# Front part of two attention layers: projections split on TensorE and ScalarE, first head's maxima between the mixes, turned values' home, rows of maxima by DMA

**Trace summary.** The page is one execution under the profiler, slowest core; times in us unless marked ns, Lnnn a source line. Parts: engine busy times, 40 slices in busy tenths (PEclk is TensorE's granted clock), DMA queues, the critical chain, the costliest instruction groups (busy, mean ns, idle before and its releaser), DMA issues. The chain is left out here.

```text
span 4340.2 us, 84067 instructions
## 1 busy us (share of the span) xinstructions
PE 3827.9 (88%) x34059; PEld 2478.5 (57%) x34059; DVE 3523.5 (81%) x4934; ACT 3181.4 (73%) x5230; POOL 69.3 (2%) x47
## 2 busy tenths in 40 slices
PE   4479999999999979999999984699999999999777
PEld 2226666666666746656566662256666666666655
DVE  6759999999999748888888847589999999998565
ACT  3369898888989558877788842488889898988322
POOL 0000000000000000000000000000000000000011
PEclk8779999999999979999999987889999999999888
DMA  4852333323232100000000007813332323232200
GB/s 114 224 147 37 49 42 46 41 39 50 39 50 33 18 20 1 2 1 1 1 1 2 1 16 208 227 23 45 44 45 39 51 38 48 39 46 22 58 1 10
DMA packets 578753, 208.41 MB, mean 48 GB/s; under 512 B 495920, under 2 KB 553392, under 8 KB 578368
## 3 DMA queue, kind: packets, MB, share of 16 engines
q1 hardware_dynamic: 578368, 203.04, 25.9%
HBM read 114.72 MB, written 88.08 MB: 47 GB/s over the span
## 5 line engine op out<-in xcount | busy, mean ns | idle before, releaser
L973 DVE TENSOR_TENSOR prob<-prob 128x1024 f16<-128x1024 f32 x1024 | 1348.6, 1365 | 136.0 <-ACT prob L870 131.5
L864 ACT ACTIVATE fold<-psum 128x512 f16<-128x512 f32 x2048 | 1202.0, 610 | 184.5 <-PE psum L753 158.4
L784 PE MATMUL psum<-vpack,prob 128*128 128x129 f16 x8192 | 1137.3, 220 | 46.8 <-DVE prob L973 44.0
L786 PE MATMUL psum<-vpack,prob 128*128 128x129 f16 x8192 | 1133.2, 220 | 0.0
L870 ACT ACTIVATE prob<-psum 128x1024 f32<-128x1024 f32 x1024 | 1050.7, 1031 | 22.4 <-PE psum L767 22.1
L784 PEld LDWEIGHTS psum<-vpack,prob 128*128 128x128 bf16 x8192 | 797.2, 98 | 235.7 <-DVE prob L973 118.9
L786 PEld LDWEIGHTS psum<-vpack,prob 128*128 128x128 f16 x8192 | 802.2, 98 | 205.4 <-issue 1.5
L753 PE MATMUL psum<-qkv 128*128 128x512 f16 x2048 | 799.6, 394 | 68.1 <-ACT fold L864 65.3
L767 PE MATMUL psum<-qkv 65*128 65x512 f16 x2048 | 782.3, 382 | 0.0
L766 PE MATMUL psum<-qkv 128*128 128x512 f16 x2048 | 777.9, 380 | 2.7 <-ACT prob L870 2.5
L959 DVE TENSOR_TENSOR fold<-fold 128x2048 f16<-128x2048 f16 (+2 forms) x768 | 599.0, 780 | 68.9 <-ACT fold L864 51.4
(11 more groups left out here) (216 smaller groups left out, 4323.4 us busy)
## 6 DMA issues: line engine op xcount, KB each, us to landing
qkv<-qk_dram SPq DMA_DIRECT2D x108, 256.0 KB, 4.8
qkv<-qk_dram SPq DMA_DIRECT2D x336, 64.0 KB, 4.2
pv_dram<-arena SPq DMA_DIRECT2D x32, 512.0 KB, 4.4
qk_dram<-fold SPq DMA_DIRECT2D x32, 512.0 KB, 5.3
v_dram<-arena SPq DMA_DIRECT2D x16, 1024.0 KB, 6.8
vpack<-v_dram SPq DMA_DIRECT2D x32, 512.0 KB, 6.9
o_dram<-o_now SPq DMA_DIRECT2D x128, 128.0 KB, 2.2
arena<-o_dram SPq DMA_DIRECT2D x128, 128.0 KB
```

What stands on the lines that cost most here:

```text
L784: pe.matmul(o_ps[:, b, 0:2 * D + 1], p_hi(i)[:, cols], v, start=kt == 0 and b % 2 == 0, stop=False, skip_group_check=True)
L786: mm = pe.matmul(o_ps[:, b, 0:2 * D + 1], p_lo(i)[:, cols], v, start=False, stop=kt == NT - 1, skip_group_check=True)
L864: act.activation(fold[:, gr % 2, i % 2, kc * QC:(kc + 1) * QC], work[p % 2], ACT.Copy, scale=1.0 / MAX_UNIT).then_inc(sem["work_copied"], 1)
L973: dve.tensor_tensor(p_lo(i), prob[:, i % PB, :], p_hi(i), ALU.subtract).then_inc(sem["lo_done"], 1)
```

**Old kernel.**

- median of 3 runs: 4344.5 us (4337.72 to 4346.48)
- the profiled execution's own time: 4341.89 us
- its span: 4340.2 us
- PE, DVE, ACT busy, share of the span: 88%, 81%, 73%
- mean granted TensorE clock: 0.948
- front part of switch layer 1, about: 45 to 305 us
- causal layer's matmuls that make rows (L1179), first and last start: 1581.6 and 2495.8 us
- DMA in 40 to 320 us: 95596 packets, 48.79 MB, 66.2% of 16 engines

**Task.**

```python
x = x + 0.5 * _L0_ffn_ref(_ln(x), ...)      # switch layer 1
x = x + _L0_attn_ref(_ln(x), ...)           # causal attention
x = x + 0.5 * _L0_ffn_ref(_ln(x), ...)      # switch layer 2
...                                         # hyper-FFN, window attention, hyper-FFN

# _L0_ffn_ref: 16 heads of 64, 8 experts, 2 chosen
q = einsum('btc,hdc->bhtd', x, Wq); k = einsum('btc,hdc->bhtd', x, Wk)
w, sel = top_k(einsum('btc,hec->bthe', x, Ws), 2)
mix_v = einsum('bthk,bthke->bthe', sigmoid(w), one_hot(sel, 8))
v = einsum('bthe,bted->bhtd', mix_v, einsum('btc,edc->bted', x, Wv))
attn = einsum('bhij,bhjd->bihd', softmax(q * scale @ k^T), v)
mask_o = one_hot(top_k(einsum('btc,hec->bthe', x, Wd), 2)[1], 8).sum(3)
res = einsum('bthe,bthd,efd->bthf', mask_o, attn, Wo).sum(2)

# _L0_attn_ref: 16 heads of 64
q, k, v = (einsum('ntc,hdc->nhtd', x, w) for w in (w_q, w_k, w_v))
y = softmax(causal(q @ k^T / 8)) @ v
return y @ w_o
```

**Modification.** Four things are changed in the switch layers' front part, and one in the causal layer.

1. Projections: the low part was `psum - hi` on VectorE, over two banks. Now TensorE adds `-1 * hi` into the same bank, by a matmul with `minus16` (minus the identity), and ScalarE copies the rest out; three banks are used in turn. The staging buffers move from `fold` to `vpack` and `prob`, and the gates' matmul uses one bank instead of two.
2. The first head's 64 pieces and maxima, which stood behind all projections and mixes, stand between them, on three banks.
3. `v_dram` is (t in group, head, group, 128) instead of (token, head, 128): a store then writes 32 x 256 B in one piece per partition, and a load of a head's values is 8 DMAs, each to every eighth partition.
4. Order of the DMAs: first rows of maxima and the first head's queries and keys are placed anew; values of head 1 come behind its queries and keys.
5. Causal layer: the 4 "row" pieces of a head (4 matmuls and a copy each) go, and SyncE moves the columns with 16 DMAs of 128 x 2 B per head.

```diff
-        ident16 = sb("ident16", [P, P], F16)
+        minus16 = sb("minus16", [P, P], F16)
-        v_dram = scratch("v_dram", (T, H, 2 * D))
+        v_dram = scratch("v_dram", (GT, H, NG8, 2 * D))
...
 def gates_pe(pe, q):
...
-                    pe.matmul(psum[:, 2 + n % 2, 0:2 * P], xn_t[:, n * P:(n + 1) * P],
+                    if n >= 1:
+                        pe.wait_ge(sem["gate_kept"], past["gate_kept"] + 2 * n)
+                    pe.matmul(psum[:, 2, 0:2 * P], xn_t[:, n * P:(n + 1) * P],
...
 def store_values(u):
-                    sp.dma_start(v_dram[u * 2 * P:(u + 1) * 2 * P].rearrange("(g t) h c -> (t h) g c", t=GT),
+                    sp.dma_start(v_dram[:, :, u * UG:(u + 1) * UG, :].rearrange("t h g c -> (t h) g c"),
                                  v_st[:, s].rearrange("p g w d -> p g (w d)")).then_inc(v_stored[s], 16)
...
 def load_values(n):
-                        sp.dma_start(vpack[:, n % 2, :, 0:2 * D], v_dram[:, n, :].rearrange("(n p) c -> p n c", p=P)).then_inc(v_loaded[n % 2], 16)
+                        for t in range(GT):
+                            sp.dma_start(vpack[t::GT, n % 2, :, 0:2 * D],
+                                         v_dram[t, n].rearrange("(n g) c -> g n c", g=P // GT)).then_inc(v_loaded[n % 2], 16)
...
 # TensorE, projections(j)
+                        def subtract_hi(u):
+                            g, c = u // NCH, u % NCH
+                            pe.wait_ge(sem["qk_hi"], past["qk_hi"] + u + 1)
+                            pe.matmul(ring[u % 3], minus16[:, :], stage[g % 4][0][:, c * QC:(c + 1) * QC], start=False, stop=True,
+                                      skip_group_check=True).then_inc(sem["qk_sub"], 1)
...
-                                if u >= 2:
-                                    pe.wait_ge(sem["qk_lo"], past["qk_lo"] + u - 1)
-                                pe.matmul(work[u % 2], w_t[:, b + j, :], xn_t[:, c * QC:(c + 1) * QC],
-                                          start=True, stop=True).then_inc(sem["qk_ready"], 1)
+                                if u >= 3:
+                                    pe.wait_ge(sem["qk_lo"], past["qk_lo"] + u - 2)
+                                pe.matmul(ring[u % 3], w_t[:, b + j, :], xn_t[:, c * QC:(c + 1) * QC],
+                                          start=True, stop=True, skip_group_check=True).then_inc(sem["qk_ready"], 1)
+                                if (w, c) != (0, 0):
+                                    subtract_hi(u - 1)
+                        subtract_hi(u)
...
 # ScalarE, projections_hi(j)
+                        def keep_lo(u):
+                            g, c = u // NCH, u % NCH
+                            act.wait_ge(sem["qk_sub"], past["qk_sub"] + u + 1)
+                            act.activation(stage[g % 4][1][:, c * QC:(c + 1) * QC], ring[u % 3], ACT.Copy).then_inc(sem["qk_lo"], 1)
...
-                                act.activation(stage[g % 4][0][:, c * QC:(c + 1) * QC], work[u % 2], ACT.Copy).then_inc(sem["qk_hi"], 1)
+                                act.activation(stage[g % 4][0][:, c * QC:(c + 1) * QC], ring[u % 3], ACT.Copy).then_inc(sem["qk_hi"], 1)
+                                if (w, c) != (0, 0):
+                                    keep_lo(u - 1)
+                        keep_lo(u)
...
 # VectorE
-                    def projections_lo(j):
...
-                                dve.tensor_tensor(lo[:, cols], work[u % 2], hi[:, cols], ALU.subtract).then_inc(sem["qk_lo"], 1)
...
 # head0, order after it (TensorE; ScalarE the same; VectorE without projections):
 #   gates 0 1, projections 0 1 2, gates 2, mix 0 1, gates 3, projections 3 4, maxima 0 1, mix 2 3,
 #   projections 5, maxima 2 3, mix 4 5, projections 6, maxima 4, mix 6, projections 7, maxima 5, mix 7, maxima 6 7
 # before: gates 0 1, projections 0 1, gates 2, mix 0 1, projections 2, gates 3, mix 2 3, projections 3, mix 4 5,
 #   projections 4 5, mix 6 7, projections 6 7, maxima 0 to 7
...
 # causal layer
-                if c >= 1:
-                    pieces.append(("row", c - 1, 0))
-            pieces.append(("row", NCH - 1, 0))
...
+                @block.sync
+                def _(sp):
+                    for n in range(H):
+                        for c in range(NCH):
+                            sp.wait_ge(sem["mx_ready"], past["mx_ready"] + n * NCH + c + 1)
+                            for b in range(QB):
+                                t = QB * c + b
+                                sp.dma_start(q_b[D:D + 1, n % 2, t * P:(t + 1) * P], mx16[:, t:t + 1],
+                                             allow_slow_non_contiguous=True).then_inc(sem[f"row{c}"], 16)
...
-                            pe.wait_ge(sem["mx_ready"], past["mx_ready"] + n * NCH + i + 1)
-                            for b in range(QB):
-                                mm = pe.matmul(bank[D:D + 1, b * P:(b + 1) * P], mx16[:, QB * i + b:QB * i + b + 1], ident16[:, :],
-                                               start=True, stop=True)
...
-                            pe.wait_ge(sem["work_copied"], past["work_copied"] + n * NA + row_at[c] + 1)
+                            pe.wait_ge(sem[f"row{c}"], past[f"row{c}"] + n * 16 * QB + 16 * QB)
...
-                            act.activation(q_b[D:D + 1, slot, i * QC:(i + 1) * QC], bank[D:D + 1, :], ACT.Copy).then_inc(sem["work_copied"], 1)
```

More of the change, by code:

```diff
@@ L210, in _ @@
                 pool.wait_ge(sem["consts"], past["consts"] + 8)
-                for m, v in ((ident, 1.0), (ident16, 1.0), (big_ident, MAX_UNIT)):
+                for m, v in ((ident, 1.0), (minus16, -1.0), (big_ident, MAX_UNIT)):
                     pool.affine_select(out=m[:, :], in_=m[:, :], compare_op=ALU.not_equal, fill=v, base=0,
@@ L537, in store_values @@
                     sp.wait_ge(sem["vals_split"], past["vals_split"] + UB * (u + 1))
-                    sp.dma_start(v_dram[u * 2 * P:(u + 1) * 2 * P].rearrange("(g t) h c -> (t h) g c", t=GT),
+                    sp.dma_start(v_dram[:, :, u * UG:(u + 1) * UG, :].rearrange("t h g c -> (t h) g c"),
                                  v_st[:, s].rearrange("p g w d -> p g (w d)")).then_inc(v_stored[s], 16)
-                for u in range(4):
-                    store_experts(u)
+                store_experts(0)
+                store_experts(1)
+                store_experts(2)
+                store_experts(3)
                 store_qk(0)
@@ L546, in moves @@
                 load(1)
-                for s in range(2):
-                    sp.wait_ge(sem[f"qk_stored{s}"], past[f"qk_stored{s}"] + 32)
-                load_qk(0)
                 store_qk(1)
+                store_qk(2)
                 store_mix(1)
@@ L557, in moves @@
                 store_values(1)
-                store_qk(2)
-                store_mix(2)
                 store_experts(6)
                 store_experts(7)
+                for s in range(2):
+                    sp.wait_ge(sem[f"qk_stored{s}"], past[f"qk_stored{s}"] + 32)
+                load_qk(0)
+                store_qk(3)
+                store_qk(4)
+                store_mix(2)
                 load(4)
@@ L565, in moves @@
                 store_values(3)
-                store_qk(3)
+                store_qk(5)
                 store_mix(3)
@@ L571, in moves @@
                 store_values(5)
-                store_qk(4)
-                store_qk(5)
+                store_qk(6)
+                load_row(0, 0)
+                load_row(0, 1)
                 store_values(6)
+                store_qk(7)
                 store_values(7)
-                store_qk(6)
-                store_qk(7)
+                load_row(0, 2)
             return gates_pe, gates_act, gates_dve, experts_lo, mix_pe, mix_act, mix_dve, moves
@@ L596, in switch_attention @@
             PV_CREDIT, OC_CREDIT, OD_CREDIT = PB, 1, 2
-            stage = [(q_a[:, 1], k_a[:, 1]), (fold[:, 0, 0], fold[:, 0, 1]), (fold[:, 1, 0], fold[:, 1, 1]),
-                     tuple(prob[:, 0:2, :].bitcast(F16).rearrange("p b (w t) -> p (b w) t", t=T)[:, k] for k in range(2))]
+            v_flat = vpack[:, :, :, :].rearrange("p s n c -> p (s n c)")
+            p_flat = prob[:, :, :].bitcast(F16).rearrange("p b c -> p (b c)")
+            stage = [(q_a[:, 1], k_a[:, 1]), (v_flat[:, 0:T], v_flat[:, T:2 * T]),
+                     (p_flat[:, 0:T], p_flat[:, T:2 * T]), (p_flat[:, 2 * T:3 * T], p_flat[:, 3 * T:4 * T])]
             gates_pe, gates_act, gates_dve, experts_lo, mix_pe, mix_act, mix_dve, moves = switch_prelude()
@@ L686, in _ @@
                     load_qk(1)
-                    for c in range(NCH - 1):
-                        load_row(0, c)
+                    load_values(1)
                     for n in range(H):
@@ L750, in piece @@
                             pe.wait_ge(sem[f"b_loaded{slot}"], past[f"b_loaded{slot}"] + 32 + 112 * (n // 2))
-                        if not (first(n) and p < 2):
+                        if not first(n):
```

(93 more changed lines are left out.)

39 lines of the change are left out of this document (17 added, 22 removed).

**Forecast.** The front parts were taken as bound by engines taking turns, program order and DMA, the causal layer by TensorE. 4344.5 us less 76 for two front parts and 30 for the causal layer gave 4238 us, range 4190 to 4295.

**Outcome.** Faster: a run takes 2.8% less time than it did.

The kernel took 4218.8 us (median of 4 runs, 4216.4 to 4220.5) against 4342.0 us before (median of 4): a ratio of 0.9720, 95% interval 0.9708 to 0.9732, or 123 us less. The forecast was 4238 us in a range of 4190 to 4295.

The account below looks back on a forecast made before the run.

Parts of the forecast that it names:

- the term for the first head's pieces: Switch layers' front part: 64 pieces at about 0.60 us of ScalarE copy, some 38 us, fill VectorE's free time between mixes.
- The front part's sum: Switch layers' front part: about 150 us of ScalarE work, 190 of TensorE, in 260; 38 us off each, 76 for both.
- The long value stores ... are worth nothing by themselves: Switch layers' front part: the values' long stores ease the DMA but bring no gain of their own.
- 30 us of 44: Causal layer: row matmuls of 24.2 us and TensorE idle times of 13.3 and 6.7 us; 30 us taken as gain.
- TensorE is the bound: Causal layer: TensorE limits it; row matmuls hold it 24.2 us, and it idles 13.3 us before and 6.7 us later.
- The way to a slower kernel: Front parts grow 20 us each by a serial chain and late loads, causal gain 15: 4370 us; slower 0.07.

**Why the prediction was right, and where it was not.**

The time came out as forecast in sign and size: 123 us less, where 106 were forecast. Its parts do not all hold, and that the sum came so near is in part luck: the term for the first head's pieces was worth nothing in the form in which it was reasoned, and gains that the forecast put at nothing or did not name (the values' layout, a third bank) stand in its place.

**The main cause.** Taking the projections' low part from VectorE was forecast to let them run beside the gates. It holds and is the largest single part: with the low part put back on VectorE the kernel lost 46 of the 123 us, and its projection matmuls sat idle 46.5 us in the first front part for VectorE, against 0.0 with the change. It removes a wait of TensorE behind VectorE's sorting of the gates (16.6 us at the longest before, of its weight loads); the subtraction did not get cheaper by much, since ScalarE now pays 0.59 us for what cost VectorE 0.69. It pays more with the new order of projections and gates beside it: with the projections changed but the old order kept, the first piece of the first head came 11.8 us sooner in the first front part, and with the new order and the new layout of the values 32 us.

**The front part's sum** was put at 38 us per layer and measured 47 and 46. Of the work counted in it, 150 us on ScalarE and 190 on TensorE, 142 and 160 were there. The 38 us are what the first head's 64 pieces add up to at 0.60 us of ScalarE copy, and these were to fill free time between the mixes. This step failed: with the maxima put last again and their first row sent in time, the kernel took 4219.3 us, the same as with them between the mixes (ratios 0.9721 and 0.9720). The copies hold ScalarE as long between the mixes (31.9 us) as at the end (31.5 us), and the interleaved pieces need the first head's queries and keys early: TensorE waits 12.6 us for that load while the DMA engines are full. The pieces did get cheaper, by the traces because they run on three banks instead of two, a part of the change that the forecast gave no price: from first to last copy 40.8 us before, 30.5 us with the maxima last on three banks. The granted clock differs too (0.50 and 1.00), but with the pieces between the mixes the first 16, on three banks, take 0.50 us each with the clock at 0.50 for half of them. No run changed the banks alone.

**"The long value stores ... are worth nothing by themselves"** failed too. With the old layout of the values put back the kernel lost 20 us, 9 per front part, at one place: the first matmul of values waited 9.3 us for its load instead of 1.1, since SyncE could issue that load only 9 us later. With the projections changed but the old order and layout kept, a front part was 22 to 24 us shorter than before; what is left of the 47 and 46 us beyond that and this layout, 13 to 16 us, goes to the new order of projections, gates and DMAs by difference only.

**The causal layer** was forecast to give 30 us of 44 and gave 34 when changed alone (4303.6 us). The size was near, the mechanism only half right. The step "TensorE is the bound" counted the row matmuls' 24.2 us and the waits around them, and left out ScalarE's row copies (64 of 0.587 us). Giving back 64 copies of 0.626 us and no matmul cost 36.3 us, as much as the whole gain; giving back 256 matmuls (24.6 us) and no copy cost 13.4 in the traced execution and 8 by the ratios. TensorE was busy for 94% of a stretch within the layer before the change (657.9 of 700 us), but with two banks its next piece waits for ScalarE's copy of the piece before the last, so a ScalarE copy in that chain is paid nearly in full. The Perfetto Trace Analysis page of the Trainium skill, under Identifying the Most-Contended Engine, says that TensorE's matmul busy share is not a good measure of how near it is to its limit; the runs agree, since at 94% busy only a third to a half of the added matmul time was paid (8 to 13 of 24.6). A wait of 6.7 us of the pieces' matmuls for the bank that the row copy held was the sign of this, and the forecast booked it to TensorE. How the gain was split between copies, matmuls and the wait of the row matmuls for the maxima is not shown: neither run gives that wait back.

**The way to a slower kernel** had two halves. A serial chain of copy, subtraction, copy at over 2 us per unit did not come: ScalarE's two copies of 0.6 us set the pace, at about 1.2 us a unit, with TensorE at a granted clock of 0.98 to 1.00 from 60 to 100 us. The queue that holds back the pieces' loads did come, as the wait of 12.6 us, but the front part got shorter all the same.

**Given back:** 6.2 us in the second switch layer's heads, 1.1 in the first's. At the start of the second layer's heads TensorE's weight loads wait 3.2 us for values and 2.3 us for the second head's queries and keys, which nobody waited for before. The rest was not followed.

**What to carry to other kernels.**

Where an engine's list holds both a long sort and short steps that others wait for, move the short steps to engines that are idle during the sort, even at the same price: the gain is the wait, not the work. Before taking an engine's busy share as the bound, give each engine a little extra work at the place in question and see how much of it is paid. When a part is undone to price it, look in the trace whether the undo brought a wait of its own: here a row of maxima queued behind 22 loads looked like 24 us of interleaving. And when work is moved, look whether it is also done in another way: here the moved pieces also got a third bank, and their row of copies was a quarter shorter wherever it stood.

**What the runs showed of the hardware.**

A column of 128 x 2 B turned into a row by DMA costs little in volume and much in place. In the quiet causal layer such DMAs landed after 4.4 us (median) and raised the DMA share of 720 us from 0.01 to 0.03; in the busy front part the median was 7.2 us, and with the 16 of them issued behind 22 loads, SyncE took 13.35 us to issue them (3.8 of these waiting for the maxima) and TensorE waited 15.9 us for the first four.

The granted clock made little difference to the pieces once they had three banks. Before, on two banks, the first head's pieces ran at the end of the front part at 0.50 (the 1.2 GHz level) after two stretches with TensorE busy 15.2 and 13.2 us of 20, and ScalarE copied for 16.8 of 20 us, one piece every 0.65 us. On three banks it copied one every 0.48 us at 1.00 (with the maxima last and the row early), and 16 in 7.95 us, or 0.50 us each, where the clock was at 0.50 for the first half of them (with the pieces between the mixes). Whether the pace on two banks rises with the clock no run shows.
